# Sixteen-head attention with unsplit float32 q and k on eight rows a head, and the projection folded into the attention loop

## The chip, the cores and the metric

The program runs on one core of a Trainium2 chip (trn2). The metric is the device time of one execution in microseconds (us). The kernel before takes 2888.3 us (the median of two runs, 2887.18 and 2889.41). The profile is one execution of the same program with a trace; its span, from the first to the last instruction, is 2885.8 us.

## The reference, cut to what matters

The program is a two-layer network on x of 8 batches x 1024 tokens x 128 features. The change touches only the first attention. Its reference, shortened:

```python
# B=8, S=1024, E=128, H=16 heads of hd=8, BLOCK=64, SCALE=1/sqrt(8)
Q, K, V = (split_heads(x @ w.T) for w in (q_w, k_w, v_w))      # B, H, S, 8
def body(carry, kv):                                           # over the 16 blocks of 64 keys
    out, m, l = carry
    scores = einsum('bhqd,bhkd->bhqk', Q, K_blk) * SCALE
    m_new = maximum(m, scores.max(-1, keepdims=True))
    corr = exp(m - m_new)
    exp_scores = exp(scores - m_new)
    chunk_sum = exp_scores.sum(-1, keepdims=True)
    l_new = chunk_sum * corr + chunk_sum                       # the former l is not carried
    out_new = out * corr + einsum('bhqk,bhkd->bhqd', exp_scores, V_blk)
    ...
out = out / l
```

The sum l that divides the output is that of the last block alone, times one plus the correction from the maximum over the first 15 blocks to the maximum over all 16. So a kernel needs two row maxima for every head and query: over the first 960 keys and over all 1024. Behind this attention stand a layer norm, a gated feed-forward of four 512-wide products, a causal attention, a mixture of 16 experts and three more layer norms; they are the same in both kernels.

## The kernel before, in words

**Projection, a stage of its own (project_qkv, L74 to L223).** For each of the 8 batches and each half of 512 tokens, TensorE makes q, k (L213) and v (L217) in float32. ScalarE and VectorE and GpSimd split q and k into three bfloat16 parts each: a copy to bfloat16 (L183), the rest (L162), a copy of the rest (L193), and what is left of that (L142). The parts go to DRAM (L71), three of q and five of k (two parts once more, so that every product of parts can be read as a stack). VectorE also zeroes rows of the stacks (L154).

**Stacks.** For a group of four heads, q_st holds nine rows of 8 (each q part three times) for each head, and k_st the k parts in the other order, so that a bfloat16 product over 72 rows adds up all nine products of parts. Zero rows fill up to 96; three more rows (96 to 98) of q_st hold the negated row maximum in three bfloat16 parts, and those of k_st hold ones. So a product over 99 rows gives score minus maximum. A head's stack lies in the free dimension: all heads use the same partitions.

**Attention (head_attention).** The work goes by units: batch b, group g of four heads, half of 512 queries; 8 units a batch, 64 in all. Within a unit, 8 tiles of 128 keys. For each tile and head TensorE makes the 128 keys x 512 queries of scores (score_tile, L508) into one of three PSUM banks in turn (ring), ScalarE takes the exponential out of it into prob (L479), and TensorE multiplies it with the padded values (values, L520) into acc, the four heads beside one another on 32 columns each. values of tile t-1 is issued between the third and the fourth score of tile t. Beside it the maxima of the unit two ahead are made: 16 times a unit (max_pair, L499), two products of 128 queries x 512 keys fill a two-bank buffer, of which VectorE takes the maxima over blocks of 64 keys (L412). At a unit's start VectorE reduces these to the two row maxima (L420, L422), and GpSimd keeps both, negates one and splits it into three parts (L369 to L380). At tile 4 TensorE turns them (L533), ScalarE copies them (L465), and SyncE's queue writes them to DRAM and reads them back into the stacks (L306, L308). At tile 2 the output of the unit before is turned by four transposes (L528), out of a copy made by VectorE (L427), and ScalarE keeps it (L457).

**What sets the order.** Every engine's order is written out by hand, with semaphores. The table TURNS gives each PSUM bank of the ring to scores and turns in a fixed order, and wait_bank waits until what was there three turns ago has been read. The first and last batch are written out; batches 1 to 6 are a loop on each engine, one batch a turn of the loop. SyncE's queue loads the stacks of the group two ahead at every even unit (L63, L64). ScalarE's queue issues the loads of all later weights at the start of the attention (L468).

Of the kernel before, what the change touches and what calls it, by code (L numbers as in the profile page):

```python
# [6 lines left out]
BF16 = mybir.dt.bfloat16  # L7
# [11 lines left out]
NB = 3  # L19
# [9 lines left out]
ROWS = NB * NB * HD  # L29
AROWS = 96  # L30
BROWS = AROWS + NB
QK_DMAS = NB + NB + 2
# [11 lines left out]
def make_identity(nc, ctx, ident, ident16, ident_done):  # L44

    block = ctx.enter_context(nc.Block())

    @block.gpsimd
    def _(pool):
        pool.memset(ident[:, :], 0.0).then_inc(ident_done, 1)  # L50
        pool.wait_ge(ident_done, 1)
        pool.affine_select(out=ident[:, :], in_=ident[:, :], compare_op=ALU.not_equal, fill=1.0, base=0,
                           pattern=[[-1, P]], channel_multiplier=1).then_inc(ident_done, 1)
        pool.wait_ge(ident_done, 2)
        pool.tensor_copy(ident16[:, :], ident[:, :]).then_inc(ident_done, 1)


def load_stacks(sp, b, g, q_scr, k_scr, q_st, k_st, stack_loaded):

    heads = slice(g * G, (g + 1) * G)  # L60
    for r in range(NB):
        rows = slice(r * NB * HD, (r + 1) * NB * HD)
        sp.dma_start(q_st[g][rows, :, :], q_scr[b, heads, :, :].rearrange("h r t -> r h t")).then_inc(stack_loaded[g], 16)  # L63
        sp.dma_start(k_st[g][rows, :, :],  # L64
                     k_scr[b, heads, r * HD:(r + NB) * HD, :].rearrange("h r t -> r h t")).then_inc(stack_loaded[g], 16)


def store_parts(sp, b, o, parts, scr, written):

    for i in range(NB if o == 0 else NB + 2):  # L70
        sp.dma_start(scr[b, :, i * HD:(i + 1) * HD, :], parts[:, o, i % NB, :]).then_inc(written, 16)  # L71


def project_qkv(nc, xT, wqT, wkT, wvT, q_scr, k_scr, v_scr, q_st, k_st, stack_loaded, parts, v_sb, qk_written, v_written):  # L74


# [3 lines left out]
    with ExitStack() as ctx:  # L80
        def sb(name, shape, dt):
            return ctx.enter_context(nc.sbuf_tensor(name, shape, dt))
# [4 lines left out]
        def two(name):  # L87
            return [sem(f"{name}{c}") for c in range(2)]

        w = [sb(f"w_{n}", [P, D], F32) for n in "qkv"]  # L90
        xt = sb("xt", [P, 2, CH], F32)
        rest = sb("rest", [P, 2, 2, CH], F32)
        proj = [[ctx.enter_context(nc.psum_tensor(f"proj_{o}{c}", [P, CH], F32)) for o in "qkv"] for c in range(2)]
        zeroed = sem("zeroed")
        w_loaded = sem("w_loaded")
        x_loaded, projected = two("x_loaded"), two("projected")
        part1, rested, part2, part3 = two("part1"), two("rested"), two("part2"), two("part3")
        v_copied = two("v_copied")
        block = ctx.enter_context(nc.Block())

        def each_batch(eng, body):

            for par in range(2):
                body(0, par)
            with eng.Fori(1, B // 2) as pair:
                for par in range(2):
                    body(pair, par)

        @block.sync
        def _(sp):  # L110
            for t, src in zip(w, (wqT, wkT, wvT)):
                sp.dma_start(t[:, :], src).then_inc(w_loaded, 16)
            for c in range(2):
                sp.dma_start(xt[:, c, :], xT[:, c * CH:(c + 1) * CH]).then_inc(x_loaded[c], 16)

            def store(pair, par):
                b = pair * 2 + par
                for o, scr in enumerate((q_scr, k_scr)):
                    for c in range(2):
                        sp.wait_ge(part3[c], b * 2 + (o + 1))  # L120
                    store_parts(sp, b, o, parts[:, par, :, :, :], scr, qk_written[par])
                for c in range(2):
                    sp.wait_ge(v_copied[c], b + 1)
                sp.dma_start(v_scr[b, :, :, :], v_sb[:, par, :, :]).then_inc(v_written[par], 16)

            for par in range(2):
                store(0, par)
            sp.wait_ge(zeroed, 2)
            sp.wait_ge(qk_written[0], QK_DMAS * 16)
            load_stacks(sp, 0, 0, q_scr, k_scr, q_st, k_st, stack_loaded)  # L130
            with sp.Fori(1, B // 2 - 1) as pair:
                for par in range(2):
                    store(pair, par)
            store(B // 2 - 1, 0)
        @block.gpsimd
        def _(pool):
            def batch(pair, par):
                b = pair * 2 + par
                for c in range(2):
                    for o in range(2):  # L140
                        pool.wait_ge(part2[c], b * 2 + (o + 1))
                        pool.tensor_tensor(parts[:, par, o, 2, c * CH:(c + 1) * CH], rest[:, c, o, :],  # L142
                                           parts[:, par, o, 1, c * CH:(c + 1) * CH],
                                           ALU.subtract).then_inc(part3[c], 1)

            each_batch(pool, batch)

        @block.vector
        def _(dve):
            def zero_rows(groups):  # L150

                for g in groups:
                    for st in (q_st[g], k_st[g]):
                        dve.memset(st[P // 2:AROWS, :, :], 0.0).then_inc(zeroed, 1)  # L154

            def batch(pair, par):
                b = pair * 2 + par
                for c in range(2):
                    for o in range(2):
                        wait(dve, part3[c], b * 2)  # L160
                        dve.wait_ge(part1[c], b * 2 + (o + 1))
                        dve.tensor_tensor(rest[:, c, o, :], proj[c][o][:, :], parts[:, par, o, 0, c * CH:(c + 1) * CH],  # L162
                                          ALU.subtract).then_inc(rested[c], 1)

            zero_rows((0, 1))
            batch(0, 0)
            zero_rows((2, 3))
            batch(0, 1)
            with dve.Fori(1, B // 2) as pair:
                for par in range(2):  # L170
                    batch(pair, par)

        @block.scalar
        def _(act):
            def batch(pair, par, last=False):
                b = pair * 2 + par
                wait(act, qk_written[par], pair * (QK_DMAS * 16))
                wait(act, v_written[par], pair * 16)
                for c in range(2):
                    cols = slice(c * CH, (c + 1) * CH)  # L180
                    for o in range(2):
                        act.wait_ge(projected[c], b * 3 + (o + 1))
                        act.activation(parts[:, par, o, 0, cols], proj[c][o][:, :], ACT.Copy).then_inc(part1[c], 1)  # L183
                    act.wait_ge(projected[c], b * 3 + 3)
                    act.activation(v_sb[:, par, c * 4:c * 4 + 4, :].rearrange("p a b -> p (a b)"), proj[c][2][:, :],
                                   ACT.Copy).then_inc(v_copied[c], 1)
                    if not (last and par == 1):
                        act.dma_start(xt[:, c, :], xT[:, bass.ds(b * S + (S + c * CH), CH)]).then_inc(x_loaded[c], 16)
                for c in range(2):
                    cols = slice(c * CH, (c + 1) * CH)  # L190
                    for o in range(2):
                        act.wait_ge(rested[c], b * 2 + (o + 1))
                        act.activation(parts[:, par, o, 1, cols], rest[:, c, o, :], ACT.Copy).then_inc(part2[c], 1)  # L193

            for par in range(2):
                batch(0, par)
            with act.Fori(1, B // 2 - 1) as pair:
                for par in range(2):
                    batch(pair, par)
            for par in range(2):  # L200
                batch(B // 2 - 1, par, True)

        @block.tensor
        def _(pe):
            pe.wait_ge(w_loaded, 3 * 16)

            def batch(pair, par):
                b = pair * 2 + par
                for c in range(2):
                    pe.wait_ge(x_loaded[c], b * 16 + 16)  # L210
                    for o in range(2):
# [12 lines left out]
def head_attention(nc, ident, ident16, q_scr, k_scr, v_scr, nm_scr, q_st, k_st, stack_loaded,  # L224
                   parts, v_sb, qk_written, v_written, o_raw, m_first, m_all, loads):

    with ExitStack() as ctx:
# [1590 lines left out]
```

## Time and profile before

| | us |
|---|---|
| runs of the kernel | 2887.18 and 2889.41, median 2888.3 |
| profiled execution, first to last instruction | 2885.8 |
| TensorE busy | 2658.6 (92%) |
| VectorE busy | 1865.3 (65%) |
| ScalarE busy | 1595.6 (55%) |
| GpSimd busy | 340.3 (12%) |

The two runs of the table are timed without a trace; the time of the profiled execution outside its span is not given, and the median stands 2.5 us above the span. In the profile, PE is TensorE's matmul, PEld its weight load, DVE is VectorE, ACT ScalarE, POOL GpSimd, and SPq and ACTq are the DMA issues of SyncE and ScalarE. A row of a group reads: line, engine, operation, output<-inputs, shape, count | busy us, mean ns of one | idle before. An "x8" in the order of time stands for eight instructions merged. A float32 matmul appears as two matmul records and two weight loads. A matmul's recorded duration includes the time until its last result is out, so matmuls that follow one another overlap in the record; the distance from start to start is what one occupies of the engine.

### The profile page before, as it was taken

How to read it: one execution, taken by the hardware profiler on the slowest of the kernel's cores; microseconds unless marked ns; L12 is line 12 of the kernel's file. 1: busy time of each engine (PE TensorE's matmuls, PEld its weight loads, DVE VectorE, ACT ScalarE, POOL GpSimd, SP SyncE). 2: the span in 40 equal slices, each digit the busy share in tenths (PEclk: the TensorE clock that was granted, in tenths of full speed). 3: DMA queues.
4: the chain of work that ended last, by engine and by line, in shares of the span. 5: the costliest groups of instructions: out<-in, count | busy, mean ns of one | idle time of the engine just before them, and what ended most of it. 6: DMA issues, size and time to landing. Idle time of an engine off the chain costs nothing. (4 is left out here: it accounts for less than half of the span.)

```text
span 2885.8 us, 43003 instructions
## 1 busy us (share of the span) xinstructions
PE 2658.6 (92%) x13064; PEld 1137.8 (39%) x13064; DVE 1865.3 (65%) x3056; ACT 1595.6 (55%) x3035; POOL 340.3 (12%) x714
## 2 busy tenths in 40 slices
PE   6799999999999999999999979999999989885776
PEld 3123233232232332332332225455555547663665
DVE  4688888788787887887888812233222227776676
ACT  4277777677676776776777752323322224443443
POOL 3400000000000000000000000111001000003332
PEclk8699999999999999999999989999999989997998
DMA  7701011101001010111110000000000000000001
GB/s 237 230 18 42 18 35 26 33 21 42 19 18 42 19 42 19 35 26 31 23 42 19 2 15 8 8 7 7 4 7 4 0 0 1 0 1 1 15 15 29
DMA packets 61448, 83.82 MB, mean 29 GB/s; under 512 B 9680, under 2 KB 29008, under 8 KB 61264
## 3 DMA queue, kind: packets, MB, share of 16 engines
q1 hardware_dynamic: 54800, 73.62, 10.1%
q10 hardware_dynamic: 6464, 7.81, 0.8%
q8 instruction: 108, 1.77, 0.3%
q14 instruction: 76, 0.62, 0.1%
HBM read 55.45 MB, written 25.95 MB: 28 GB/s over the span
## 5 line engine op out<-in xcount | busy, mean ns | idle before, releaser
L412 DVE TENSOR_REDUCE blk_max<-max_ps 128x16 f32<-128x1024 f32 x1024 | 1205.1, 1218 | 269.7 <-PE max_ps L499 269.4
L479 ACT ACTIVATE prob<-bank 128x512 f32<-128x512 f32 x2048 | 1128.9, 596 | 436.8 <-PE bank L508 415.9
L508 PE MATMUL bank<-X,k_stack 99*128 99x512 bf16 x2048 | 720.1, 387 | 36.8 <-issue 27.1
L499 PE MATMUL max_ps<-k_stack,X 96*128 96x512 bf16 x2048 | 631.5, 390 | 15.7 <-PEq L80 11.1
L520 PE MATMUL bank<-prob,v_pad 128*32 128x512 f32 x4096 | 550.6, 610 | 0.7 <-ACT prob L479 0.7
L508 PEld LDWEIGHTS bank<-X,k_stack 99*128 99x128 bf16 x2048 | 167.5, 97 | 679.0 <-ACT prob L479 536.0
L499 PEld LDWEIGHTS max_ps<-k_stack,X 96*128 96x128 bf16 x2048 | 200.6, 99 | 242.2 <-DVE blk_max L412 31.6
L761 DVE SCALAR_TENSOR_TENSOR gated<-ring,w_s,silu 128x512 f32<-128x512 f32 x64 | 46.9, 749 | 342.7 <-ACT silu L824 256.8
L813 ACT ACTIVATE hid<-ring,w_g 128x512 f32<-128x512 f32 x128 | 88.0, 687 | 301.8 <-PE ring L890 301.7
L890 PE MATMUL ring<-gated,w_h 128*128 128x512 f32 x512 | 224.9, 592 | 0.0
L890 PE MATMUL ring<-hid,w_h 128*128 128x512 f32 x512 | 224.8, 592 | 0.0
L520 PEld LDWEIGHTS bank<-prob,v_pad 128*32 128x32 f32 x4096 | 80.8, 108 | 216.9 <-ACT prob L479 129.1
L890 PEld LDWEIGHTS ring<-hid,w_h 128*128 128x128 f32 x512 | 96.1, 190 | 115.3 <-issue 115.3
L890 PEld LDWEIGHTS ring<-gated,w_h 128*128 128x128 f32 x512 | 95.0, 190 | 108.1 <-issue 107.9
L874 PE MATMUL ring<-x1T,w_w 128*128 128x512 f32 x256 | 116.8, 600 | 0.7 <-ACT x1T L809 0.7
L353 POOL TENSOR_TENSOR v_pad<-v_in,zeros 128x256 f32<-128x256 f32 x32 | 23.1, 723 | 768.9 <-PE bank L520 580.6
L1024 ACT ACTIVATE pT<-turned 128x512 f32<-128x512 f32 (+2 forms) x96 | 43.6, 489 | 124.7 <-PE turned L1147 124.7
L1157 PE MATMUL outp<-xov,pT 128*128 128x128 f32 x576 | 77.9, 281 | 16.4 <-DVE pre_d L1069 9.0
L824 ACT ACTIVATE silu<-ring,w_s 128x512 f32<-128x512 f32 x64 | 42.4, 685 | 87.7 <-PE ring L874 86.5
L369 POOL TENSOR_TENSOR m_first<-first_max,zeros 128x16 f32 (+1 forms) x64 | 14.5, 226 | 641.9 <-DVE row_max L422 641.9
L1157 PEld LDWEIGHTS outp<-xov,pT 128*128 128x128 f32 x576 | 71.4, 193 | 31.2 <-issue 20.1
L427 DVE COPY oT<-bank 128x512 f32<-128x512 f32 x64 | 43.6, 681 | 49.0 <-PE bank L520 49.0
(186 smaller groups left out, 2316.8 us busy)
## 6 DMA issues: line engine op xcount, KB each, us to landing
X<-q_scr SPq DMA_DIRECT2D x96, 192.0 KB
k_stack<-k_scr SPq DMA_DIRECT2D x96, 192.0 KB
k_scr<-o_raw SPq DMA_DIRECT2D x40, 256.0 KB, 4.7
q_scr<-o_raw SPq DMA_DIRECT2D x24, 256.0 KB, 4.0
v_scr<-o_raw SPq DMA_DIRECT2D x8, 512.0 KB, 5.4
v_in<-v_scr SPq DMA_DIRECT2D x8, 512.0 KB, 7.5
x_in<-in_x SPq DMA_DIRECT2D x16, 256.0 KB, 2.8
out<-fin SPq DMA_DIRECT2D x8, 512.0 KB, 3.2
```

Of the source, the lines that this page charges most:

```text
L412: dve.tensor_reduce(blk_max[:, u % 2, s, :], max_ps[s % 2][:, :].rearrange("p (n k) -> p n k", k=KBLK), AX_X, ALU.max).then_inc(max_taken, 1)
L427: dve.tensor_copy(oT[:, :], acc[:, :]).then_inc(acc_copied, 1)
L479: act.activation(prob[:, t % 2, h, :], ring[bank_of(("s", t * G + h))][:, :], ACT.Exp, scale=SCALE0).then_inc(exp_done, 1)
L499: mm = pe.matmul(max_ps[s % 2][:, k * CH:(k + 1) * CH], q_st[g][0:AROWS, h, q0:q0 + P], k_st[g][0:AROWS, h, k * CH:(k + 1) * CH], start=Tr ...
L508: pe.matmul(ring[bank_of(turn)][:, :], k_st[g][0:BROWS, h, t * P:(t + 1) * P], q_st[g][0:BROWS, h, half * CH:(half + 1) * CH], start=True, ...
L520: mm = pe.matmul(acc[32 * h:32 * h + 32, :], v_pad[g % 2][:, t, h, :], prob[:, t % 2, h, :], start=(t == 0), stop=(t == NT - 1))
L761: dve.scalar_tensor_tensor(gated[:, m, :], ring[(2 * m + 1) % 4][:, :], scales["s2"][:, m:m + 1], silu[:, m % 2, :], ALU.mult, ALU.mult).t ...
L813: act.activation(dst[:, m, :], ring[n % 4][:, :], ACT.Gelu, scale=scale[:, m:m + 1]).then_inc(gelu_done, 1)
L874: pe.matmul(ring[(2 * m + o) % 4][:, :], w[:, m * P:(m + 1) * P], x1T[:, :], start=True, stop=True).then_inc(ab_done, 1)
L890: mm = pe.matmul(ring[n % 4][:, :], w[:, k, m * P:(m + 1) * P], src[:, k, :], start=(k == 0), stop=(k == MC - 1))
L1024: act.activation(pT[i % 2][:, p * QT:p * QT + n, :].rearrange("p a b -> p (a b)"), turned[k % 2][:, 0:n * P], ACT.Copy).then_inc(turn_copi ...
L1157: mm = pe.matmul(outp[:, 0:D], pT[i % 2][:, j, :], xov[par][:, j, :], start=(j == 0), stop=(j == i))
```

## The change

Q and k stay float32 and unsplit. A head's 8 rows lie at partitions 32h to 32h+7 of the stack of its group (h is 0 to 3), one more row holds the negated maximum (in q_st) or ones (in k_st). The scores of a head are a float32 product over 9 rows, those for the maxima over 8. A max_pair now makes one half (512) of the keys for two heads (0 and 1, or 2 and 3) instead of both halves for one head. The maxima are made one and a half units ahead (LEAD) instead of two. The projection stage is gone: batch b+1 is projected in six pieces during batch b, at tiles 1 and 6 of units 1, 2 and 5, through the ring of banks, each copied by ScalarE once. v is written straight to where it is read. The maxima are turned in float32 by four transposes, copied whole (128x512) by ScalarE and moved by four SBUF to SBUF DMAs of one row each. GpSimd makes two operations a unit for them instead of seven. The later weights are loaded by SyncE's queue. Only the difference of the two maxima is kept, so the stage behind the attention has no subtraction.

```diff
-ROWS = NB * NB * HD
-AROWS = 96
-BROWS = AROWS + NB
 ...
-                for k in range(2):
-                    mm = pe.matmul(max_ps[s % 2][:, k * CH:(k + 1) * CH], q_st[g][0:AROWS, h, q0:q0 + P],
-                                   k_st[g][0:AROWS, h, k * CH:(k + 1) * CH], start=True, stop=True)
+                for e in range(2):
+                    rows = slice((2 * pair + e) * 32, (2 * pair + e) * 32 + HD)
+                    mm = pe.matmul(max_ps[half][:, e * CH:(e + 1) * CH], q_st[g][rows, q0:q0 + P],
+                                   k_st[g][rows, half * CH:(half + 1) * CH], start=True, stop=True)
...
+                rows = slice(h * 32, h * 32 + HD + 1)
-                pe.matmul(ring[bank_of(turn)][:, :], k_st[g][0:BROWS, h, t * P:(t + 1) * P],
-                          q_st[g][0:BROWS, h, half * CH:(half + 1) * CH], start=True, stop=True).then_inc(scored, 1)
+                pe.matmul(dst, k_st[g][rows, tile * P:(tile + 1) * P], q_st[g][rows, part * CH:(part + 1) * CH],
+                          start=True, stop=True).then_inc(scored, 1)
...
+            def project(n, j, dst):
+                c = j % 2
+                if j == 0:
+                    pe.wait_ge(x_loaded, n * 16 + 16)
+                if j < 4:
+                    mm = pe.matmul(dst, w[j // 2][:, :], xt[:, c * CH:(c + 1) * CH], start=True, stop=True)
+                else:
+                    for i in range(QT):
+                        mm = pe.matmul(dst[:, i * D:(i + 1) * D], xt[:, (c * QT + i) * P:(c * QT + i + 1) * P], w[2][:, :],
+                                       start=True, stop=True)
+                mm.then_inc(projected, 1)
...
+            def turn_max(unit):
+                pe.wait_ge(max_split, unit + 1)
+                bank = ring[bank_of(("n", 0))]
+                for q in range(QT):
+                    mm = pe.transpose(bank[:, q * P:(q + 1) * P], max_parts[:, q, :], ident[:, :])
+                mm.then_inc(max_turned, 1)
...
                             score_tile(b, u, tile, h, last)
+                            if h < 2:
+                                i = 2 * tile + h
+                                ahead, s = 1 + (i + LEAD) // TILES, (i + LEAD) % TILES
+                                if not (last and u + ahead >= UNITS):
+                                    max_pair(b + (u + ahead) // UNITS, unit + ahead, u + ahead, s)
...
+                sp.wait_ge(max_copied, unit + 1)
+                for h in range(G):
+                    sp.dma_start(q_st[g][32 * h + HD:32 * h + HD + 1, part * CH:(part + 1) * CH],
+                                 maxT[32 * h:32 * h + 1, :]).then_inc(bias_loaded, 16)
...
+            def copy_max(unit, u):
+                act.wait_ge(max_turned, unit + 1)
+                wait(act, bias_loaded, unit * 64)
+                act.activation(maxT[:, :], ring[bank_of(("n", 0))][:, :], ACT.Copy).then_inc(max_copied, 1)
```

In max_pair, s counts 0 to 15, with pair = s // 8, so the eight calls of the first four tiles of a unit work on heads 2 and 3 (of the next unit), and those of tiles 4 to 7 on heads 0 and 1 (of the unit after it). The order of the calls on TensorE within a tile is as before: score 0, max_pair, score 1, max_pair, score 2, values of the tile before, score 3.

## Rows read from the trace of the kernel before

**Rows 1.** Busy time of four stages (us from the span's start); core row heads the columns.

```profile
core 0: us, PE busy (x) PEld busy (x) DVE busy (x) ACT busy (x) POOL busy (x), PEclk, DMA share, GB/s
96.00:137.00 41.00, 32.33 (x65) 4.76 (x66) 36.66 (x33) 0.27 (x1) 19.19 (x20) 0.50 0.82 236
...
1116.00:1314.00 198.00, 191.97 (x1064) 58.47 (x1064) 160.46 (x154) 142.65 (x272) 14.39 (x60) 0.98 0.13 29
...
1656.00:1695.00 39.00, 34.26 (x199) 8.17 (x199) 2.04 (x4) 33.37 (x67) 1.46 (x7) 1.00 0.01 2
...
1699.30:2885.80 1186.50, 1047.19 (x4360) 640.34 (x4360) 549.02 (x1800) 411.23 (x779) 171.86 (x184) 0.95 0.03 7
```

**Rows 2.** Order of time in one tile: start us, us, engine, instruction.

```profile
1002.43 2.12 ACT L479 ACTIVATE prob<-bank 128x512 f32<-128x512 f32 x4 [0.72 <-PE bank L508]
...
1003.08 2.35 DVE L412 TENSOR_REDUCE blk_max<-max_ps 128x16 f32<-128x1024 f32 x2 [0.41 <-PE max_ps L499]
1003.10 0.59 PE L499 MATMUL max_ps<-k_stack,X 96*128 96x512 bf16 x2
1003.32 0.10 PEld L508 LDWEIGHTS bank<-X,k_stack 99*128 99x128 bf16 x1
1003.54 0.38 PE L508 MATMUL bank<-X,k_stack 99*128 99x512 bf16 x1
1003.84 0.16 PEld L520 LDWEIGHTS bank<-prob,v_pad 128*32 128x32 f32 x8 [0.42 <-ACT prob L479]
1003.85 1.07 PE L520 MATMUL bank<-prob,v_pad 128*32 128x512 f32 x8
...
1004.84 0.39 PE L508 MATMUL bank<-X,k_stack 99*128 99x512 bf16 x1
...
1005.07 0.60 PE L528 MATMUL bank<-ident,oT 128*128 128x128 f32 x4
...
1007.12 1.06 PE L520 MATMUL bank<-prob,v_pad 128*32 128x512 f32 x8
```

**Rows 3.** The costliest groups that the argument uses.

```profile
L412 DVE TENSOR_REDUCE blk_max<-max_ps 128x16 f32<-128x1024 f32 x1024 | 1205.1, 1218 | 269.7 <-PE max_ps L499 269.4
...
L479 ACT ACTIVATE prob<-bank 128x512 f32<-128x512 f32 x2048 | 1128.9, 596 | 436.8 <-PE bank L508 415.9
...
L890 PE MATMUL ring<-hid,w_h 128*128 128x512 f32 x512 | 224.8, 592 | 0.0
...
L890 PEld LDWEIGHTS ring<-hid,w_h 128*128 128x128 f32 x512 | 96.1, 190 | 115.3 <-issue 115.3
```

**Rows 4.** The values of the same tile in a narrow window, four of eight begun.

```profile
1003.85 0.64 PE L520 MATMUL bank<-prob,v_pad 128*32 128x512 f32 x4
```

**Rows 5.** Order of time at the turn of the loop over batches.

```profile
524.97 0.10 PEld L508 LDWEIGHTS bank<-X,k_stack 99*128 99x128 bf16 x1 [6.44 <-issue]
...
528.13 1.94 PE L520 MATMUL bank<-prob,v_pad 128*32 128x512 f32 x8
```

**Rows 6.** Order of time in the projection and up to the first score.

```profile
6.72 2.04 PE L213 MATMUL proj_q<-xt,w_q 128*128 128x512 f32 x2 [6.72 <-DMA xt<-in_xT]
...
8.55 1.91 PE L213 MATMUL proj_k<-xt,w_k 128*128 128x512 f32 x2
...
10.26 1.92 PE L217 MATMUL proj_v<-w_v,xt 128*128 128x128 f32 x8
...
103.13 2.17 PE L499 MATMUL max_ps<-k_stack,X 96*128 96x512 bf16 x4 [0.19 <-DVE blk_max L412]
105.48 2.17 PE L499 MATMUL max_ps<-k_stack,X 96*128 96x512 bf16 x4 [0.18 <-DVE blk_max L412]
...
137.27 0.63 PE L508 MATMUL bank<-X,k_stack 99*128 99x512 bf16 x1
```

**Rows 7.** DMA issues with KB each and median us to landing.

```profile
k_scr<-o_raw SPq DMA_DIRECT2D x40, 256.0 KB, 4.7
q_scr<-o_raw SPq DMA_DIRECT2D x24, 256.0 KB, 4.0
...
nm_scr<-negT SPq DMA_DIRECT2D x64, 12.0 KB, 1.4
```

**Rows 8.** Order of time: weight loads issued first and last, stack and maxima issues.

```profile
96.06 0.34 ACTq L468 DMA_DIRECT2D w_wo<-in_woT  x1
...
114.27 2.51 ACTq L468 DMA_DIRECT2D w_eb<-in_eb  x3
...
130.46 0.38 SPq L64 DMA_DIRECT2D k_stack<-k_scr  x1
```

More of the change, by code:

```diff
@@ L53, in _, with head_attention, sb @@
                            pattern=[[-1, P]], channel_multiplier=1).then_inc(ident_done, 1)
[L54 to L74, printed above, removed]
+def head_attention(nc, t, ident, X, q_scr, k_scr, o_raw, m_diff, loads):
     with ExitStack() as ctx:
-        def sb(name, shape, dt):
+        def sb(name, shape, dt=F32):
             return ctx.enter_context(nc.sbuf_tensor(name, shape, dt))
@@ L97, in project_qkv @@
[L97 to L201, printed above, removed]
@@ L224, in head_attention @@
[L224 to L251 removed]
+        TILES = G * QT
@@ L401, in batch @@
                         pad_values(b + g // NG, g % NG, b * NG + g)
-                    if not (last and n == UNITS):
-                        tile0 = b * NT + (n % 2) * QT + (NT if n == UNITS else 0)
-                        negate_max(b * UNITS + n, tile0, n)
+                    if not (last and u == UNITS - 1):
+                        split_max(unit + 1, tile_rows(b, u + 1), u + 1)
             each_batch(pool, batch)
@@ new lines, in score_tile, with values @@
+            def score_tile(b, u, tile, h, last):
+                g, part = u // 2, u % 2
+                turn = ("s", tile * G + h)
+                rows = slice(h * 32, h * 32 + HD + 1)
+                wait_bank(turn, b, u, last)
+                dst = ring[bank_of(turn)][:, :]
+                pe.matmul(dst, k_st[g][rows, tile * P:(tile + 1) * P], q_st[g][rows, part * CH:(part + 1) * CH],
+                          start=True, stop=True).then_inc(scored, 1)
+            def values(b, unit, u, tile):
@@ L544, in batch @@
                     unit = b * UNITS + u
-                    ahead = not (last and u >= UNITS - 2)
-                    for t in range(NT):
-                        if t == 0:
-                            pe.wait_ge(bias_loaded, unit * 16 + 16)
+                    pe.wait_ge(bias_loaded, unit * 64 + 64)
+                    for tile in range(NT):
                         for h in range(G):
                             if h == G - 1:
-                                if t > 0:
-                                    values(b, unit, u, t - 1)
+                                if tile > 0:
+                                    values(b, unit, u, tile - 1)
@@ L554, in batch @@
                                 elif not (first and u == 0):
                                     values(b, unit - 1, u - 1, NT - 1)
-                            score_tile(b, u, t, h, last)
-                            if ahead and h < 2:
-                                max_pair(b + (u + 2) // UNITS, unit + 2, u + 2, 2 * t + h)
-                        if t == 2 and not (first and u == 0):
-                            wait_bank(pe, ("o", 0), unit, False)
-                            turn_output(unit - 1)
@@ new lines, in batch @@
+                        if tile == 2 and not (first and u == 0):
+                            wait_bank(("o", 0), b, u, last)
+                            turn_output(unit - 1)
+                        if tile == 5 and not (last and u == UNITS - 1):
+                            wait_bank(("n", 0), b, u, last)
+                            turn_max(unit + 1)
+                        if tile in (1, 6) and piece_of(u, tile // 6) is not None and not last:
+                            wait_bank(("p", tile // 6), b, u, last)
+                            project(b + 1, piece_of(u, tile // 6), ring[bank_of(("p", tile // 6))][:, :])
```

423 lines of the change are left out of this document (199 added, 224 removed).

## The prediction

> **What bounds the kernel now.** I read the busy time by stage first. The attention is the only stage that the change rewrites; one batch of it takes 198 us, with TensorE busy 192, VectorE 160 and ScalarE 143, at a granted clock of 0.98 [rows 1]. So TensorE sets its pace. Then the order of time inside one tile. Around the values, one matmul starts behind the other: a bfloat16 product takes 0.22 us from start to start (1003.10 to 1003.54 for two), and ScalarE and VectorE wait for TensorE (0.72 and 0.41 us) [rows 2]. The two groups of the other engines say the same for the whole run: 437 and 270 us idle, nearly all on TensorE [rows 3]. The stages behind the attention, from 1699.3 on, take 1186.5 us [rows 1] and are not touched. What comes before the first score takes 137.3 us [rows 6].
>
> **Price of a float32 product.** It is two records. At 1.2 GHz the projection of k takes 1.71 us from its start to the next (8.55 to 10.26) [rows 6], so 0.86 at 2.4 GHz; the feed-forward gives 224.8/512 = 0.44 a record, 0.88 a product [rows 3]. I take 0.86. A bfloat16 product of 96 or 99 rows costs 0.22. No row shows a float32 product over 8 rows. The price goes by the columns that stream, as far as rows tell: 96 and 99 rows cost the same, and a bank of 512 columns is the same here. So one new product alone costs four times the old one, and eight of them a tile (four scores, four for maxima) cost 6.9 us if nothing overlaps, against 8 x 0.22 = 1.8 now.
>
> **What overlap there can be.** The new products of different heads lie at different 32-row strips. The trace shows overlap for the other direction, 32-column strips: eight records of values, 3.4 us one by one, are over from start to start in 0.99 us (1003.85 to 1004.84) [rows 2], with four passes running at once in the first 0.4 us [rows 4]. From the start of the score ahead of them (1003.54) to that of the score behind is 1.30, less 0.22 for that score: values cost 1.08 us a tile, 0.86 of it streaming and 0.22 for filling, emptying and going over. Values use all 128 rows, the scores all 128 columns, so the two can't overlap, and values are a barrier once a tile. The bounds of a score are thus 0.86 (nothing overlaps) and 0.22 (four at once). Nearest is the row on values, so I take full overlap between strips and none within one.
>
> Then the order by hand decides. Between two barriers TensorE gets score 3, score 0, max_pair, score 1, max_pair, score 2. In tiles 0 to 3 the maxima are of heads 2 and 3: strip 2 has two maxima and a score, strip 3 a score and two maxima. That is three products deep, 2.58 us. In tiles 4 to 7 the maxima are of heads 0 and 1: no strip has over three, but if starts keep the order of the program, strip 0's maximum waits for score 0, that of strip 1 starts beside it, score 1 waits for it, the next maximum of strip 1 for that, and score 2 stands behind them all: four deep, 3.44 us. With values 3.66 and 4.52 us, mean 4.09 a tile.
>
> The second chain gives no more. Score 2 needs the bank that the exponential of the last score 3 frees: 0.86, some 0.2 until its result is out, 0.6 for the exponential [rows 3], then score 2 for 0.86 is 2.5 us, beside 2.58.
>
> **A unit.** Eight tiles are 32.7 us. The output turn, recorded with 0.60 [rows 2], stays, and the maxima's turn now is four float32 transposes like it: 1.2 together. Six projections a batch, 0.86 streaming and up to 0.22 for going over between strips and whole array, are 6.5/8 = 0.8 a unit. So 34.7 us a unit, 277.6 a batch. At the turn of the loop PE stands 6.4 us for no cause shown and then runs for a while at 1.2 GHz (values 1.94 us) [rows 5]; a clock of 0.98 over 198 us is 4 us lost [rows 1]. I keep 10 us: 288 a batch. Eight are 2304, less 4 for the last, which makes no maxima ahead at its end: 2300 us, against 1562 now (1699.3 less 137.3).
>
> **What lies beside it and costs nothing.** VectorE: 16 reductions of 1218 ns [rows 3] and under 1.5 us of small work, 21 us a unit of 34.7. ScalarE: 32 exponentials at 0.53 (2.12 for four) [rows 2], a copy of maxima of 0.6 instead of a small one, 0.45 for pieces, under 19 us. If the cover went (a unit near 21 us) these would be next. GpSimd's five operations less end a chain that is hidden. The four row DMAs for the maxima replace two hops of 1.4 us to landing each [rows 7] and stand in SyncE's queue behind stack loads: now eight issues of 0.38 [rows 8] instead of six, 3 us. All is due three tiles, some 12 us, after the turn at tile 5. If it came late, the first score of a unit would stand, and all behind it on TensorE. The wait of copy_max on bias_loaded, and of load_x and the stores, stand at least a unit behind what they wait for. Two subtractions behind the attention are worth 2 us.
>
> **Start.** Projection starts at 6.72 [rows 6]; six pieces at 1.71 end at 17; store and load of stacks, 4 to 4.7 us to landing [rows 7] and eight issues of 0.38, end near 27. Then 24 pairs of maxima: 1.2 each if VectorE paces them, as now (2.35 for two, at 1.2 GHz [rows 6]), 1.7 if TensorE at 1.2 GHz does, 28 to 41 us. The weight issues, 20.7 us from 96.06 to 116.78 [rows 8], now stand ahead of the first maxima in SyncE's queue, from about 30 to 51, when the maxima of unit 0 are just ready: nothing, up to 15. First score at 65 us (55 to 80), 72 earlier than now.
>
> **Sum.** 65 + 2300 + 4 for the last output turn + 1184.5 = 3553 us of span. The median of the runs stands 2.5 above the span before, so 3556 us, 23% slower.
>
> A page speaks on the order of starts. The first four records of values begin before any of the second passes [rows 4]. The Trainium skill, TensorE: Matmul & The Clock Gate, Part 3 (The mechanism), says that matmuls start and end in strict program order. By this rule the sum is the one above; were the strips free of each other, it is the first rival's. The rows don't tell them apart, since they fit any order in which the passes were issued.
>
> **Rivals.**
> *Strips run free of order.* Then tiles 4 to 7 are three deep too: 3.66 a tile, 31.3 a unit, 260 a batch, 2079 in all, 3335 us. For it: rows 4. Against: nothing in the trace lets a matmul pass one that waits.
> *Weight loads within a strip are not hidden.* A float32 load takes 190 ns, hidden in the feed-forward (0.44 a record with it) [rows 3]. If each of 6 or 8 records a tile paid 0.10 to 0.19 us, a tile costs 4.79 to 5.42, and the whole 3913 to 4235, about 4070 us. Against: all eight loads of values are in after 0.16 us while the first passes run [rows 2].
> The Trainium skill, in that same part, says that a weight load overlaps a matmul in flight only where the row group differs, which would bring this rival on. The trace disagrees for 128 rows, and shows no smaller strip.
> *No overlap between row strips.* A tile is 6.88 + 1.08 = 7.96, a unit 65.7, a batch 536: 5537 us. Against: column strips overlap fully.
> *The clock stays at 1.2 GHz in the attention,* since 8 of 128 rows are in use: tiles of 7.3 and 9.0 us, the turns doubled as well, about 5750 us. For it: from 96 to 137 us the clock stood at 0.50 with PE busy 32 of 41 us [rows 1]. Against: the new stage has no gaps between matmuls.
> *Faster.* Values and scores overlap too, four products wide throughout: 8 x 0.86/4 + 0.86 = 2.58 a tile, 20.6 + 2.0 a unit, 191 a batch, 1526 in all, 2782 us. VectorE with 21 us a unit would just be hidden. The point from which it decides: with 72 us won at the start, the attention may take 1634, 204 a batch, 24.3 a unit, 2.8 a tile; at a longer tile the change loses. Three deep without any cost of values is already 2.58. For it: without maxima a unit ahead, ScalarE was busy 33 of 39 us [rows 1], so little else limits. Against: strips cross, and 0.22 a tile is spent on going over now.
> That the change doesn't do what it says: a bfloat16 path kept for scores. The diff has no cast left, so no chance of its own.
>
> **Chances.** The forecast 0.52; strips free 0.18; loads exposed 0.10; no overlap 0.07; low clock 0.05; faster 0.06; near no change, by a mix of these, 0.02. The range takes in the first three with the bounds of the start and of the loop's turn, 3250 to 4300, and leaves out the rest, 0.20. A measurement of this kernel tells 2% from no change. Faster 0.06, same 0.02, slower 0.92.
>
> **What would show it.** Values start to values start 3.7 us in tiles 0 to 3 and 4.5 in tiles 4 to 7, two or three records of L499's and L508's successors running at once; ScalarE and VectorE idle on PE in every tile; first score near 65 us; a batch near 288 us; clock near 1 in the attention. Equal tiles of 3.7 are the first rival; records one behind another, 0.43 apart throughout, the third. I am wrong if a tile falls under 2.8 us, or if SyncE's row DMAs hold the first score of each unit.

## The result and the profile after

The changed kernel takes 5631.65 us (median of two runs, 5629.82 and 5633.47) against 2888.3: a ratio of 1.950, with a 95% interval of 1.943 to 1.958. The forecast was 3556 us with a range of 3250 to 4300. The direction was right and the size was not. The rival that the prediction priced at about 5750 us with a chance of 0.05, the low clock, is what happened.

The page of the changed kernel, its busy times and two lines of its 40 slices:

```profile
PE 5462.4 (97%) x17352; PEld 2033.5 (36%) x17352; DVE 1877.5 (33%) x3014; ACT 1672.1 (30%) x3003; POOL 227.7 (4%) x361
...
PE   8999999999999999999999999999999899998867
...
PEclk5555555555555555555555555555555699999989
```

TensorE is busy throughout, and through the whole attention its granted clock is 5 tenths. The busy time by stage follows in the columns of [rows 1]. Of the last three numbers of a row the first, PEclk, is the granted clock as a share of 2.4 GHz.

```profile
12.40:15.20 2.80, 2.80 (x19) 2.13 (x17) 0.00 (x0) 1.79 (x3) 0.00 (x0) 1.00 0.56 228
15.30:19.00 3.70, 0.00 (x0) 0.00 (x0) 0.00 (x0) 0.57 (x1) 0.72 (x1) 1.00 0.37 135
19.20:22.40 3.20, 0.00 (x0) 0.00 (x0) 0.00 (x0) 0.00 (x0) 0.00 (x0) 0.50 0.48 78
22.50:62.00 39.50, 39.50 (x94) 12.28 (x96) 27.37 (x24) 0.00 (x0) 1.07 (x3) 0.50 0.37 108
500.00:3500.00 3000.00, 2999.66 (x8830) 951.93 (x8827) 903.53 (x827) 857.19 (x1511) 32.95 (x109) 0.50 0.02 5
4450.00:5627.90 1177.90, 1042.77 (x4360) 637.00 (x4360) 546.70 (x1797) 409.51 (x776) 171.72 (x184) 0.95 0.03 8
```

The end of the projection, 128 rows deep, has the clock at 1.00, which is 2.4 GHz. Then TensorE stands still from 15.2 to 22.5 us, and in this pause the clock falls to 0.50, 1.2 GHz, before the first product over 8 rows. From there on it doesn't come back: not in the first maxima, although TensorE is busy without a gap (39.50 of 39.50 us), and not in the 3000 us of the long stretch. So few rows are not what brought the clock down here. They are in what ran when it failed to rise. The stages behind, unchanged, are at 0.95 as before. All that the change lost lies in the attention: from the first score at 69.3 us to the last exponential at 4443 us, where it was 137.3 to 1699.3. The start is 68 us shorter, as the change meant it to be.

One tile of the changed kernel, in order of time (start us, us, engine, instruction):

```profile
2003.26 1.94 PE L404 MATMUL bank<-prob,v_pad 128*32 128x512 f32 x8
...
2005.12 1.22 PE L392 MATMUL bank<-q_stack,k_stack 9*128 9x512 f32 x2
2005.13 1.22 PE L381 MATMUL max_ps<-k_stack,q_stack 8*128 8x512 f32 x1
2005.15 2.05 PE L392 MATMUL bank<-q_stack,k_stack 9*128 9x512 f32 x3
...
2006.15 1.06 PE L381 MATMUL max_ps<-k_stack,q_stack 8*128 8x512 f32 x1
...
2006.99 2.76 PE L381 MATMUL max_ps<-k_stack,q_stack 8*128 8x512 f32 x5
...
2010.55 1.94 PE L404 MATMUL bank<-prob,v_pad 128*32 128x512 f32 x8
```

Values to values is 7.29 us here, with nothing else between. The 3.27 of [rows 2] (1003.85 to 1007.12) has an output turn between; a plain tile of the kernel before, the one ahead of it, took 2.84 (1001.01 to 1003.85):

```profile
1001.01 1.06 PE L520 MATMUL bank<-prob,v_pad 128*32 128x512 f32 x8
```

Values alone take 1.86 us to the next start (2003.26 to 2005.12) where they took 0.99. In between, two things can be read. First, four products begin within 0.03 us, three scores and a maximum: strips do run side by side. Second, the third score is score 1, which stands in the program behind both products of the first max_pair; but only one product of L381 has begun by then, and the other comes no earlier than 2006.15. So a product whose strip is free passes one that waits for its strip.

The start ran nearly as the forecast had it, with 69.3 us for the first score against 65:

```profile
22.50 1.22 PE L381 MATMUL max_ps<-k_stack,q_stack 8*128 8x512 f32 x2 [7.26 <-DMA k_stack<-k_scr]
...
63.73 1.12 PE L419 MATMUL bank<-ident,max_parts 128*128 128x128 f32 x4
69.30 1.19 PE L392 MATMUL bank<-q_stack,k_stack 9*128 9x512 f32 x1 [4.46 <-DMA q_stack<-maxT]
```

The 24 pairs of maxima took 1.7 us each (22.5 to 63.7), the higher of the two prices that the forecast gave them.

### The profile page after: what moved, and what is told of

Same layout as the page of the kernel before. It is cut to its first block and busy times, and to the rows that moved or that the text cites. A ratio compares the mean times of both kernels' runs of the same rounds, so it can differ in the third digit from the quotient of the medians.

```text
span 5627.9 us, 50881 instructions
## 1 busy us (share of the span) xinstructions
PE 5462.4 (97%) x17352; PEld 2033.5 (36%) x17352; DVE 1877.5 (33%) x3014; ACT 1672.1 (30%) x3003; POOL 227.7 (4%) x361
## 5 line engine op out<-in xcount | busy, mean ns | idle before, releaser
L381 PE MATMUL max_ps<-k_stack,q_stack 8*128 8x512 f32 x4096 | 2670.2, 1081 | 7.6 <-DMA k_stack<-k_scr 7.3
L392 PE MATMUL bank<-q_stack,k_stack 9*128 9x512 f32 x4096 | 2601.3, 1118 | 11.2 <-ACT prob L320 6.8
L320 ACT ACTIVATE prob<-bank 128x512 f32<-128x512 f32 x2048 | 1174.7, 596 | 2997.0 <-PE bank L392 2776.3
L236 DVE TENSOR_REDUCE blk_max<-max_ps 128x2 f32<-128x1024 f32 x512 | 627.7, 1226 | 2685.1 <-remote 1422.2
L381 PEld LDWEIGHTS max_ps<-k_stack,q_stack 8*128 8x128 f32 x4096 | 903.4, 323 | 885.5 <-issue 855.2
L392 PEld LDWEIGHTS bank<-q_stack,k_stack 9*128 9x128 f32 x4096 | 779.3, 312 | 1127.0 <-issue 1005.6
L404 PE MATMUL bank<-prob,v_pad 128*32 128x512 f32 x4096 | 991.0, 1061 | 0.7 <-ACT prob L320 0.7
L239 DVE TENSOR_REDUCE blk_max<-max_ps 128x16 f32<-128x1024 f32 x512 | 627.2, 1225 | 285.2 <-PE max_ps L381 285.2
L404 PEld LDWEIGHTS bank<-prob,v_pad 128*32 128x32 f32 x4096 | 103.0, 140 | 770.6 <-ACT prob L320 554.1
L412 PEld LDWEIGHTS bank<-ident,oT 128*128 128x128 f32 x256 | 45.8, 217 | 97.3 <-issue 97.3
```

The source lines that it names most:

```text
L236: dve.tensor_reduce(blk_max[:, u % 2, heads, q, 0], max_ps[half][:, :].rearrange("p (e k) -> p e k", e=2), AX_X, ALU.max).then_inc(max_tak ...
L239: dve.tensor_reduce(blk_max[:, u % 2, heads, q, 1:NBLK], max_ps[half][:, :].rearrange("p (e n k) -> p e n k", e=2, k=KBLK), AX_X, ALU.max) ...
L320: act.activation(prob[:, tile % 2, h, :], ring[bank_of(("s", tile * G + h))][:, :], ACT.Exp, scale=SCALE0).then_inc(exp_done, 1)
L381: mm = pe.matmul(max_ps[half][:, e * CH:(e + 1) * CH], q_st[g][rows, q0:q0 + P], k_st[g][rows, half * CH:(half + 1) * CH], start=True, sto ...
L392: pe.matmul(dst, k_st[g][rows, tile * P:(tile + 1) * P], q_st[g][rows, part * CH:(part + 1) * CH], start=True, stop=True).then_inc(scored, 1)
L404: mm = pe.matmul(acc[32 * h:32 * h + 32, :], v_pad[g % 2][:, tile, h, :], prob[:, tile % 2, h, :], start=(tile == 0), stop=(tile == NT - 1))
```

## The experiments

Three theories on the clock were set against one another. *Rows*: the clock is low because the matmuls occupy only 8 or 9 rows of a strip. *Strips*: it is low because short strips run side by side, or because of float32 in them. *Gaps*: it is low because of the stop at values once a tile. The six runs up to the one on turns were timed once each, the four behind it four times each.

**Strips filled with zero rows.**

```diff
-                    rows = slice((2 * pair + e) * 32, (2 * pair + e) * 32 + HD)
+                    rows = slice((2 * pair + e) * 32, (2 * pair + e) * 32 + 31)
...
-                rows = slice(h * 32, h * 32 + HD + 1)
+                rows = slice(h * 32, h * 32 + 32)
```

The row of the maximum moves to row 31 of the strip, and q_st is set to zero once at the start; k_st holds ones in the added rows.

> The kernel after, with each head's strip filled with zero rows, so that a score is a product over 32 rows and one for maxima over 31; count, order and results as before. Theory 'rows' (the clock is granted by how much of the array the matmuls occupy, and 8 or 9 of a strip's 32 rows are too few): the granted clock of the attention goes from 0.50 to near 1 and the time to about 3500 us (64 units of 34 to 35 us, 65 at the start, 1185 behind). Theory 'strips' (several short strips at once, or float32 in them, keep the clock low whatever they hold) and theory 'gaps' (the stop at values once a tile keeps it low): clock 0.50, 5630 us within 1%.

Measured: 3703.9 us. Two stretches of its attention by stage, the second nearly the whole:

```profile
500.00:600.00 100.00, 100.00 (x566) 37.24 (x565) 53.28 (x51) 52.21 (x95) 1.94 (x7) 1.00 0.02 6
...
400.00:2400.00 2000.00, 1988.19 (x10547) 711.30 (x10544) 1041.20 (x988) 1003.31 (x1804) 39.96 (x130) 0.96 0.03 9
```

Rows of zeros, which add nothing to any sum, give the clock back. In this run too it fell in the pause behind the projection, at 19 us, but it came back at 107 us, and a fall at a turn of the loop over batches was made good within 10 to 51 us. The zeros take 1928 us off the 5632, out of the 2743 that the change had added. The number of strips, the type and the stops at values are the same, so the theories of strips and gaps fall. It took 200 us more than expected; the order of time shows where (below). Even so the change loses against the kernel before, 3704 us to 2888.

**Products over all 128 rows.**

```diff
-                rows = slice(h * 32, h * 32 + HD + 1)
+                rows = slice(0, P)
```

The same is done in max_pair, and the maximum goes to a tile that no product reads.

> The kernel after, with every product for scores and maxima taken over all 128 rows of the stacks, no strips: it leaves out the separation of the heads (each score is the sum over four) and the subtraction of the maximum. Eight float32 products a tile follow one another. Theories 'rows' and 'strips': clock near 1, a tile of 8 x 0.86 + 1.08 = 8.0 us, about 5500 us. Theory 'gaps': clock 0.50, about twice that in the attention, 9700 us.

Measured: 5442 us; its row for a long stretch of the attention:

```profile
500.00:3500.00 3000.00, 2996.64 (x9205) 1183.79 (x9205) 942.22 (x861) 921.46 (x1577) 34.62 (x114) 1.00 0.02 6
```

The clock is 1.00 with the same stop at values. It fell in the same pause as in the changed kernel, at 19 us, and was back at 26 us. Eight products in a row at 2.4 GHz are even 190 us faster than strips side by side at 1.2 GHz. The overlap of strips was worth less than the clock it lost.

**The kernel before, with 8 and 9 rows.**

```diff
-                                   k_st[g][0:AROWS, h, k * CH:(k + 1) * CH], start=True, stop=True)
+                                   k_st[g][0:8, h, k * CH:(k + 1) * CH], start=True, stop=True)
...
-                          q_st[g][0:BROWS, h, half * CH:(half + 1) * CH], start=True, stop=True).then_inc(scored, 1)
+                          q_st[g][0:9, h, half * CH:(half + 1) * CH], start=True, stop=True).then_inc(scored, 1)
```

The other operand of each product is cut in the same way.

> The kernel before, whose bfloat16 products read 8 (maxima) and 9 (scores) rows instead of 96 and 99, at the same partitions, one after the other as before: it leaves out eight of the nine products of parts and the maximum. Theory 'rows': the clock falls to 0.50 in the attention, a tile takes 8 x 0.43 + 2.1 = 5.5 us instead of 2.9, and the time is about 4200 us. Theories 'strips' and 'gaps': clock 0.98 and 2888 us as before, since a matmul's price goes by its columns.

Measured: 4145.9 us.

```profile
595.10:598.40 3.30, 3.30 (x19) 1.00 (x18) 2.36 (x2) 2.40 (x5) 0.00 (x0) 1.00 0.02 5
598.50:620.00 21.50, 21.50 (x66) 4.69 (x65) 10.53 (x10) 9.59 (x19) 1.05 (x6) 0.50 0.00 1
...
600.00:1100.00 500.00, 499.52 (x1492) 114.86 (x1492) 234.82 (x212) 211.23 (x381) 19.33 (x82) 0.50 0.06 14
```

The same count of bfloat16 matmuls with the same columns, with less in them, is 1261 us slower than the kernel before beside it (2885.2 us). No strip, no float32 product of scores and no new order is in this kernel. So too few rows alone are enough to keep the clock low. Three times in the attention it rose, as at 595 us, at the end of an output turn, and each time it was down again within one tile (the first two rows), though TensorE was busy 3.30 of 3.30 and 21.50 of 21.50 us.

**The same with 32 rows.**

> As the run with 8 and 9 rows, but with 32 rows in both products: it leaves out the other rows. Theory 'rows': the granted clock lies at or above that of the run with 8 rows, and the time between 2888 and 4200 us accordingly. The other theories: 2888 us.

Measured: 3576.1 us. Four stretches that follow one another:

```profile
137.00:417.00 280.00, 280.00 (x835) 64.47 (x834) 134.26 (x123) 119.29 (x215) 12.27 (x52) 0.50 0.07 16
417.00:649.00 232.00, 230.22 (x1281) 66.94 (x1279) 192.36 (x183) 172.85 (x329) 15.88 (x67) 1.00 0.13 29
649.00:1028.00 379.00, 373.46 (x1113) 86.00 (x1114) 176.19 (x159) 157.58 (x284) 16.56 (x68) 0.50 0.07 16
1028.00:1213.00 185.00, 182.61 (x1016) 53.51 (x1015) 152.41 (x145) 137.18 (x261) 12.27 (x52) 1.00 0.13 29
```

The same loop runs at either level for hundreds of us. A batch takes 202 us at the one and 357 at the other. The falls at 649 and 1213 us, and a third at 1773, come while TensorE stands still at a turn of the loop over batches, as behind the projection in the changed kernel. The fourth, at 2329 us, comes in the last batch. The rises at 417 and 1028 us, and two more at 1588 and 2237, come with no gap, and each at the end of the four transposes of an output turn, which use all 128 rows. The fall at 649 and the rise at 1028:

```profile
647.63 0.38 PE L508 MATMUL bank<-X,k_stack 32*128 32x512 bf16 x1
654.26 0.60 PE L508 MATMUL bank<-X,k_stack 32*128 32x512 bf16 x1 [6.25 <-issue]
...
1027.74 1.09 PE L528 MATMUL bank<-ident,oT 128*128 128x128 f32 x4
```

The kernel before has the same stop, 6.15 us at 525, and its clock falls in it as well:

```profile
522.00:524.90 2.90, 0.00 (x0) 0.00 (x0) 0.00 (x0) 0.00 (x0) 0.00 (x0) 0.50 0.02 4
525.00:531.60 6.60, 6.60 (x19) 1.67 (x20) 3.14 (x3) 2.75 (x5) 1.34 (x5) 0.50 0.02 6
532.00:540.00 8.00, 8.00 (x50) 2.56 (x49) 6.60 (x6) 5.81 (x11) 0.47 (x3) 1.00 0.00 0
```

With 96 and 99 rows it is back about 10 us after the fall, with 32 rows 379 us after it, and with 9 rows in the changed kernel not before the attention ends. That is what the rows change most plainly: how long the clock stays down after a stop. Why some output turns bring it back and most don't is open, and no run here changes the turns alone in this kernel.

**Strips filled to 16 rows**, the edit of the first run with 16 and 15 instead of 32 and 31.

> As the kernel with each strip filled to 32 rows (3704 us), but filled to 16 rows (maxima 15) with zeros. Theory 'rows in use set the clock': less of the array is in use than with 32, so the granted clock lies between that of 9 rows (0.50 in the attention) and of 32 (0.96), and the time between 3704 and 5630 us. Theory 'it is enough that a strip holds more than 8 or 9 rows': 3704 us.

Measured: 5632.4 us, clock 0.50 over the whole attention, just as with 9 rows:

```profile
500.00:3500.00 3000.00, 2999.81 (x8831) 951.86 (x8827) 903.68 (x827) 857.14 (x1511) 33.07 (x109) 0.50 0.02 5
```

That is at the outer end of the first expectation and far from the second: filling strips to 16 rows gave nothing back at all.

**Turns between values and score 3.** This one is on the version with 32 rows, to find what its 3704 us hold beyond the forecast. The forecast had each turn at 0.6 us.

```diff
                             if h == G - 1:
                                 ...
+                                if tile == 2 and not (first and u == 0):
+                                    wait_bank(("o", 0), b, u, last)
+                                    turn_output(unit - 1)
+                                ...
                             score_tile(b, u, tile, h, last)
...
-                        if tile == 2 and not (first and u == 0):
-                            wait_bank(("o", 0), b, u, last)
-                            turn_output(unit - 1)
```

The maxima's turn, the pieces, TURNS and ScalarE's copies move the same way.

> The kernel with strips filled to 32 rows, but each turn and each projected piece is issued directly behind values and ahead of score 3, instead of behind score 3. Theory 'a turn isolates score 3': behind score 3 it makes a second barrier in the tile, so that score 3 runs alone (0.86 us and the filling and emptying), and the bank left free for a piece makes the chain score, exponential, score one step longer. Then the distances of 5.41 us go to about 4.6, those of 4.75 to 3.85, a unit from 35.8 to about 32.5, the whole from 3704 to about 3500 us. Rival 'the four transposes and their waits cost 1.5 us wherever they stand': 3700 us.

Measured: 3428.7 us, 275 us less. A turn in the version with 32 rows before this edit, in order of time:

```profile
573.06 1.07 PE L406 MATMUL bank<-prob,v_pad 128*32 128x512 f32 x8
574.06 1.12 PE L394 MATMUL bank<-q_stack,k_stack 32*128 32x512 f32 x2
575.11 0.66 PE L414 MATMUL bank<-ident,oT 128*128 128x128 f32 x4
575.70 0.69 PE L394 MATMUL bank<-q_stack,k_stack 32*128 32x512 f32 x1
...
578.47 1.07 PE L406 MATMUL bank<-prob,v_pad 128*32 128x512 f32 x8
```

Score 3 stands alone from 574.06 to 575.11, for the transposes need all rows. Values to values is 5.41 us here and 3.86 where nothing is between, which makes 1.55 for a turn:

```profile
559.44 1.07 PE L406 MATMUL bank<-prob,v_pad 128*32 128x512 f32 x8
560.44 0.70 PE L394 MATMUL bank<-q_stack,k_stack 32*128 32x512 f32 x2
...
563.30 1.07 PE L406 MATMUL bank<-prob,v_pad 128*32 128x512 f32 x8
```

With the edit:

```profile
574.44 1.07 PE L408 MATMUL bank<-prob,v_pad 128*32 128x512 f32 x8
575.44 0.70 PE L396 MATMUL bank<-q_stack,k_stack 32*128 32x512 f32 x2
...
578.29 1.07 PE L408 MATMUL bank<-prob,v_pad 128*32 128x512 f32 x8
579.29 0.66 PE L416 MATMUL bank<-ident,oT 128*128 128x128 f32 x4
579.88 0.70 PE L396 MATMUL bank<-q_stack,k_stack 32*128 32x512 f32 x2
```

Score 3 again begins beside score 0 (two of L396 at 579.88), a turn costs 0.59 (579.29 to 579.88), and values to values is 4.44. The distances of 4.8 and 4.7 us behind an unused piece's bank, one each a unit, fell to 3.85, so those came from the order too. A unit without pieces, its eight distances added up, went from 35.75 to 32.0 us.

**Two bfloat16 parts in the strips.** Float32 fills 9 of a strip's 32 rows with numbers and the rest with zeros for the clock's sake. Three products of two-part numbers fill 24, and a bfloat16 product costs a quarter of a float32 one (0.22 against 0.86 us).

```diff
+QPARTS, KPARTS = (0, 0, 1), (0, 1, 0)
...
-                sp.dma_start(q_scr[n], raw[:, 0, :]).then_inc(q_stored, 16)
+                for i, part in enumerate(QPARTS):
+                    sp.dma_start(q_scr[n, :, i * HD:(i + 1) * HD, :], raw[:, 0, part, :]).then_inc(q_stored, 16)
...
+                dve.tensor_tensor(raw[:, j // 2, 1, cols], src, raw[:, j // 2, 0, cols], ALU.subtract).then_inc(piece_split, 1)
```

> The kernel after with q and k as two bfloat16 parts each; three products of parts lie in 24 rows of a head's strip, the maximum as one bfloat16 row (it cancels between sum and output), zeros up to 32 rows. It leaves out the product of the two small parts and the third parts. Theory 'rows, and then the next engine': the products cost a quarter, three deep 0.65 us, with values 1.75 a tile; VectorE (16 x 1.2 and 1.5 us) then bounds a unit at about 21 us, clock near 1, whole about 2690 us, faster than both kernels. Rival 'TensorE waits too much for its clock': it is busy 1.75 of 2.5 us, the clock falls to 0.50, a tile takes 3 x 0.43 + 2.2 = 3.5 us, the whole about 3150 us.

Measured: 2727.0 us, ratio to the kernel before 0.947 (0.943 to 0.951). It is faster than both kernels, but it keeps less of q and k than either: two bfloat16 parts without the product of the two small ones, where the kernel before has three parts and the changed kernel the whole float32 numbers. A long stretch of its attention, and a few rows of one tile in order of time:

```profile
200.00:1400.00 1200.00, 1074.39 (x7195) 302.76 (x7192) 1027.68 (x1009) 940.74 (x1799) 40.00 (x130) 0.96 0.07 20
```

```profile
703.44 2.16 ACT L339 ACTIVATE prob<-bank 128x512 f32<-128x512 f32 x4 [0.32 <-PE bank L413]
703.82 1.23 DVE L240 TENSOR_REDUCE blk_max<-max_ps 128x2 f32<-128x1024 f32 x1
...
704.62 1.07 PE L425 MATMUL bank<-prob,v_pad 128*32 128x512 f32 x8
```

VectorE is now busy 1028 of 1200 us and ScalarE 941, where ScalarE waited 0.72 us before each group of four in [rows 2] and waits 0.32 here. TensorE is no longer the sole bound. The plain units of this version take 21.3 us, against 23.8 before, and the clock stays at 0.96 with TensorE busy 90% by the record. The rival on waiting falls.

**The same with 25 rows.**

> As the run before it, with strips of 25 rows (24 for maxima) instead of 32. If only part of a strip in use lowers the clock, it is slower than the 32-row version by the time at 1.2 GHz; if 25 rows are enough, the same time within 1%.

Measured: four runs from 2994 to 3138 us, with a median of 3052.7. The mean granted clock of the whole program was 0.82 in the fastest and 0.76 in the slowest. The row is from a run of 3053 us.

```profile
100.00:1860.00 1760.00, 1658.42 (x8622) 388.57 (x8621) 1227.23 (x1192) 1134.23 (x2166) 46.90 (x154) 0.70 0.06 16
```

Seven zero rows are worth 267 us by the fastest of the four runs and 411 by the slowest. The clock is 0.70 as a mean over the attention; the trace has it go up and down between the two levels.

**Both together**: turns between values and score 3 in the version with two parts, beside that version again.

> The version with two bfloat16 parts in strips of 32 rows (2727 us), with the turns and pieces issued between values and score 3. If the gain of that order in float32 (4.1 us a unit) came from isolated float32 products, a bfloat16 product of 0.22 us leaves a quarter of it: the units with a piece go from 24.5 to about 23 us, the others from 21.3 to about 20.7, where VectorE's 20.5 us stand, and the whole to about 2680 us. Rival: VectorE bounds all units already, 2727 us within 1%. Other rival: copies of turns now stand ahead of the last exponential on ScalarE, which values of the next tile wait for, and it is slower, up to 2760 us.

> The same kernel as the run with 2727 us, beside the reordered one on one chip: 2727 us within 1%.

Measured: 2719.2 us (ratio 0.942, 0.937 to 0.948) and 2725.1 us (0.945, 0.941 to 0.948). The intervals overlap, so the order is worth nothing that these runs can tell. Plain units went from 21.3 to 21.0 us. The expected 2680 us were not reached; the time is that of the rival on VectorE, which said 2727 us within 1%. A stretch of 100 us has VectorE busy for 91, but TensorE shows 92, so this row doesn't tell which of the two sets the pace.

```profile
500.00:600.00 100.00, 92.31 (x648) 27.07 (x648) 91.04 (x91) 81.02 (x161) 3.08 (x10) 1.00 0.06 17
```

## Why the prediction was wrong

**The step that failed is the clock of the attention.** The forecast priced every product at 2.4 GHz and gave the low clock 0.05, with "Against: the new stage has no gaps between matmuls". There were no gaps (2999.66 us busy of 3000), and the clock was 0.50 for the whole attention, 1.94 us for values instead of 1.07. The runs with 9, 32 and 128 rows a product showed that the rows in use decide here, and the traces show where: the clock fell in the pause of 7.26 us ahead of the first maxima, which the forecast had in its times but not in its clock, and products over 8 and 9 rows did not bring it back. The one row that spoke for a low clock was that of products over 96 rows with gaps (96 to 137 us in [rows 1]); it says nothing of 8 rows, so the absence of gaps should not have been taken as reason enough for 0.05. Filling the strips removes 1928 us, 70% of what the change cost. The rival that I had was right in cause. That its price came near, 5750 against 5632, is in part luck: it had 8.1 us a tile, where 7.29 is the plain one, and 1.2 us a turn, where 3.0 was measured (10.33 less 7.30 from values to values).

**Full overlap between strips, none within one: right.** Four products start within 0.03 us.

**Starts keep the order of the program: wrong.** Tiles 4 to 7 are as short as tiles 0 to 3, 7.29 us at 1.2 GHz and 3.85 at 2.4, so both are three deep, as the first rival said. The forecast had 3.66 and 4.52. The Trainium skill, TensorE: Matmul & The Clock Gate, Part 3 (The mechanism), has matmuls start in strict program order; the measured start of score 1 ahead of the second product of L381 (2005.15 against 2006.15 or later) disagrees for different strips, and the measurement decides.

**Weight loads within a strip are hidden: right to reject.** In the run with 32 rows a float32 load takes 190 ns in the record, and the records of a strip follow at 0.43 us, the streaming alone. The Trainium skill, in that same part, lets a load overlap a matmul in flight only where the row group differs; in this run loads within a strip are hidden as well, and the measurement decides.

**Three deep at 2.4 GHz: undersized.** 2.58 + 1.08 = 3.66 was forecast, 3.85 measured. Values take 1.00 us to the next start (559.44 to 560.44), and the three products 2.86 until values can start again (560.44 to 563.30), 0.28 more than their streaming.

**Turns: undersized.** 0.6 us each was forecast; 1.55 measured, since score 3, issued between values and the turn, ran alone. Moved, the turn costs 0.59. The pieces cost 1.08 each, as forecast (4.80 to 5.88 us). I also missed that a bank left empty for a piece lengthens the chain of score, exponential, score by some 0.9 us twice a unit.

**These errors nearly cancel.** A unit at 2.4 GHz takes 35.75 us without pieces and 38.0 with them, where 34.7 was forecast for all: tiles 4 to 7 were priced too high, and turns and banks too low. The run with 32 rows, which is the forecast's case without its clock error, took 3704 against 3556. That this is so near is in part luck, since errors of opposite sign met.

**What was to cost nothing cost nothing.** VectorE and ScalarE were busy 904 and 857 us of 3000. The row DMAs held only the first score of all, for 4.46 us, which is most of what 69.3 has over 65. In all the rest the idle time of TensorE ahead of scores adds up to some 7 us:

```profile
L392 PE MATMUL bank<-q_stack,k_stack 9*128 9x512 f32 x4096 | 2601.3, 1118 | 11.2 <-ACT prob L320 6.8
```

**The rival on the other side** (values and scores overlapping) didn't occur: no score and no maximum starts between 2003.26 and 2005.12. Its aim, a tile under 2.8 us, was met only with two bfloat16 parts, at 21.3 us for eight tiles, by products at a quarter of the price.

## What to carry to other kernels

Before a matmul is cut down to few rows, look at the granted clock of the first stage that has such matmuls, and at the stops ahead of it: here products over 8 and 9 rows left every matmul, also those over 128 rows, at twice its time. If the rows aren't needed, zeros in them cost nothing where they lie in the same strip: at 1.2 GHz a plain tile took 7.30 us with 32 rows and 7.29 with 9. Fill the strip whole and measure, since 16 rows gave nothing back in this kernel and 25 only a part with two bfloat16 parts. More parts of the numbers may be put there instead of zeros. And where products run side by side in strips, put everything that needs the whole array directly beside the barrier that is there anyway.

## What the hardware showed that I had not expected

- Zero rows count. One operand of the added rows was all zeros and the result was the same; the time went from 5632 to 3704 us and the clock of the attention from 0.50 to 0.96.
- The level holds. With 32 rows in the kernel before the same loop stayed at 0.50 for 379 us and at 1.00 for 232 us. The changed kernel stayed at 0.50 from 19 us to the end of the attention, 4400 us, although TensorE was busy nearly without a gap.
- One stop is enough to lose the level, and the rows decide when it returns: after a stop of some 6 us it took 7 to 10 us over 96 and 99 rows and 379 over 32.
- Products in different strips pass one another, and those in one strip do not. What stays open is what the two levels depend on beyond the rows of a matmul, since strips of 16 rows, four at once, stayed at 0.50.
